# Issuing the key stacks of an attention kernel from ScalarE's DMA queue

### Which function is being tuned?

```python
def reference(x, ctx, mask, Wq, bq, Wk, bk, Wv, bv, lut, gate_idx, up_idx, down_idx):
    # attention: t = layernorm(x), s = ctx, both (B, 256, 512)
    q = einsum('oc,bct->bot', Wq, t) + bq[None, :, None]
    k = einsum('oc,bcs->bos', Wk, s) + bk[None, :, None]
    v = einsum('oc,bcs->bos', Wv, s) + bv[None, :, None]
    # split in 16 heads of 16
    dot = einsum('bhdt,bhds->bhts', q, k) / sqrt(16)
    m = mask[:, :, :, None] * mask[:, :, None, :]
    amap = softmax(m * dot - (1.0 - m) * 1e6) * m
    x = x + einsum('bhts,bhds->bhdt', amap, v).reshape(B, 256, 512)
    # network, 512 -> 1376 -> 512
    y = layernorm(x)
    h = silu(y @ lut[gate_idx].T) * (y @ lut[up_idx].T)
    return x + h @ lut[down_idx].T
```

### What does the change do?

The six DMAs of each key stack are issued by ScalarE, in its own order of instructions, instead of by SyncE after the six of the query stack. In the prologue they stand behind the rounding of the first half's parts; in the turns they stand behind the exponential of turn 1 (second half of the batch) and of turn 33 (first half of the next batch). They wait for the same parts and the same readers, and count on the same semaphore.

```diff
             def stack(b, half, readers):
 
-                for which, (dst, src, parts) in enumerate(((qs, qp, QPART), (ks, kp, KPART))):
-                    sp.wait_ge(parts_rdy, b * 4 + 2 * half + which + 1)
-                    settle(sp, settled)
-                    wait(sp, t_done, readers)
-                    for slot in range(SLOTS):
-                        sp.dma_start(dst[slot * D:(slot + 1) * D, half, :, :],
-                                     src[:, parts[slot], :]).then_inc(stack_in[half], 16)
+                sp.wait_ge(parts_rdy, b * 4 + 2 * half + 1)
+                settle(sp, settled)
+                wait(sp, t_done, readers)
+                for slot in range(SLOTS):
+                    sp.dma_start(qs[slot * D:(slot + 1) * D, half, :, :],
+                                 qp[:, QPART[slot], :]).then_inc(stack_in[half], 16)
...
+            def stack_keys(b, half, readers):
+
+                act.wait_ge(parts_rdy, b * 4 + 2 * half + 2)
+                wait(act, t_done, readers)
+                for slot in range(SLOTS):
+                    act.dma_start(ks[slot * D:(slot + 1) * D, half, :, :],
+                                  kp[:, KPART[slot], :]).then_inc(stack_in[half], 16)
+
...
                         round_part(0, half, which, part)
+                if half == 0:
+                    stack_keys(0, 0, 0)
...
                         act.activation(probs[:, g % 2, i, :], ps_t[:, m % 2, :], ACT.Exp,
                                        scale=0.25).then_inc(exp_done, 1)
+                        if m == 1:
+                            stack_keys(b, 1, b * TURNS)
+                        if not last and m == TURNS // 2 + 1:
+                            stack_keys(b + 1, 0, b * TURNS + TURNS // 2)
```

### What did one profiled run look like?

The page is one execution under the profiler, slowest core; times in us unless marked ns, Lnnn a source line. Parts: engine busy times, 40 slices in busy tenths (PEclk is TensorE's granted clock), DMA queues, the critical chain, the costliest instruction groups (busy, mean ns, idle before and its releaser), DMA issues.

```text
span 357.1 us, 6572 instructions; the slowest of 8 cores (344.9 to 357.1 us)
## 1 busy us (share of the span) xinstructions
PE 294.2 (82%) x2588; PEld 133.8 (37%) x2588; DVE 235.6 (66%) x463; ACT 136.8 (38%) x260; POOL 85.6 (24%) x118
## 2 busy tenths in 40 slices
PE   0078177969998989987983998999989989999896
PEld 0044011314332234322220332223268875688742
DVE  6858499875879787777971889784806655144500
ACT  1011011643565664645660665667761112021100
POOL 7070304221145121544422036110502200000000
PEclk9998655897999999998995899999999999999999
DMA  6859953996156995634898466444212200000001
GB/s 178 171 124 201 265 162 62 199 207 197 39 170 181 245 244 209 212 68 165 216 135 217 154 206 224 142 155 137 64 47 61 89 2 31 29 3 2 1 0 59
DMA packets 21315, 47.04 MB, mean 132 GB/s; under 512 B 5658, under 2 KB 12786, under 8 KB 21284
## 3 DMA queue, kind: packets, MB, share of 16 engines
q0 software_dynamic: 7552, 33.47, 31.2%
q1 hardware_dynamic: 12484, 12.24, 17.7%
q10 hardware_dynamic: 1248, 0.92, 1.4%
HBM read 32.69 MB, written 6.45 MB: 110 GB/s over the span
## 4 chain that ended last, share of the span: by engine, by line
PE 53%; DMA 19%; DVE 11%; SPq 9%; issue 4%; ACT 2%; ACTq 1%; DVEq 0%
PE ps_j L1039 14%; DMA ks<-kp 13%; PE ps_d L1185 8%; PE ps_u L1173 7%; SPq L368 7%; PE ps_g L1173 7%; PE ps_t L1126 6%; PE ps_o L1077 6%; DVE mx L759 5%; DMA bv_b<-bv 4%; PE ps_s L1047 4%; DVE onehot L779 2%; ACT probs L642 1%; DMA qs<-mt 1%; SPq L388 1%
## 5 line engine op out<-in xcount | busy, mean ns | idle before, releaser
L759 DVE TENSOR_REDUCE mx<-ps_s 128x1 f32<-128x512 f32 x128 | 85.4, 686 | 36.7 <-PE ps_s L1047 35.9
L642 ACT ACTIVATE probs<-ps_t 128x512 f32<-128x512 f32 x128 | 73.2, 598 | 39.7 <-PE ps_t L1126 39.7
L1039 PE MATMUL ps_j<-onehot,diag 128*32 128x416 fp8e4 x1280 | 73.7, 352 | 3.1 <-DVE full L727 1.4
L1047 PE MATMUL ps_s<-ks,qs 102*128 102x512 bf16 x128 | 53.3, 437 | 13.3 <-DMA ks<-kp 7.3
L779 DVE TENSOR_SCALAR onehot<-spread,bits 128x832 uint32<-128x832 uint32 x80 | 56.1, 709 | 10.1 <-PE ps_j L1039 10.0
L1126 PE MATMUL ps_t<-qs,ks 104*128 104x512 bf16 x128 | 49.5, 402 | 12.7 <-DMA ks<-kp 11.5
L1039 PEld LDWEIGHTS ps_j<-onehot,diag 128*32 128x32 f16 x1280 | 27.4, 97 | 48.8 <-issue 27.8
L1126 PEld LDWEIGHTS ps_t<-qs,ks 104*128 104x128 bf16 x128 | 11.8, 98 | 66.2 <-ACT probs L642 27.1
L1077 PE MATMUL ps_o<-probs,vt 128*17 128x512 f32 x256 | 35.9, 636 | 0.6 <-ACT probs L642 0.6
L486 POOL DMA_DIRECT2D spread<-word_rows x20 | 11.8, 589 | 101.5 <-DVE onehot L779 59.0
L1173 PE MATMUL ps_g<-xt,w_hi 128*128 128x256 f16 (+1 forms) x176 | 30.0, 273 | 0.7 <-ACT xt L656 0.7
(11 more groups left out here) (109 smaller groups left out, 302.4 us busy)
## 6 DMA issues: line engine op xcount, KB each, us to landing
spread<-word_rows POOLq DMA_DIRECT2D x20, 832.0 KB, 5.7
idx_sb<-idx POOLq DMA_DIRECT2D x20, 416.0 KB, 7.3
word_rows<-words POOLq DMA_DIRECT2D x20, 208.0 KB, 5.7
qs<-qp SPq DMA_DIRECT2D x24, 128.0 KB, 7.0
ks<-kp SPq DMA_DIRECT2D x24, 128.0 KB, 9.8
xn<-x SPq DMA_DIRECT2D x2, 512.0 KB, 7.3
cm<-ctx SPq DMA_DIRECT2D x2, 512.0 KB, 10.7
num<-o_sb SPq DMA_DIRECT2D x32, 32.0 KB
```

Source lines behind the costliest of these rows:

```text
L642: act.activation(probs[:, g % 2, i, :], ps_t[:, m % 2, :], ACT.Exp, scale=0.25).then_inc(exp_done, 1)
L759: dve.tensor_reduce(mx[:, (hb // 4) % 2, col:col + 1], ps_s[:, max_bank(m), :], X, ALU.max).then_inc(mx_done, 1)
L1039: ins = pe.matmul(dst, lhs, rhs, start=start, stop=stop)
L1047: pe.matmul(ps_s[:, max_bank(m), :], qs[0:XROW, half, h, i * P:(i + 1) * P], ks[0:XROW, half, h, :], start=True, stop=True).then_inc(s_don ...
```

### How fast was the old version?

| what | value |
|---|---|
| median time of 3 runs (lowest, highest) | 359.13 us (354.43, 361.34) |
| the profiled execution's own time | 359.98 us |
| its span on the slowest core | 357.1 us |
| mean granted TensorE clock, share of full speed | 0.928 |
| TensorE (PE) busy | 294.2 us, 82% |
| VectorE (DVE) busy | 235.6 us, 66% |
| ScalarE (ACT) busy | 136.8 us, 38% |
| GpSimd's DMA queue (q0) | 7552 packets, 33.47 MB, 31.2% of 16 engines |
| SyncE's DMA queue (q1) | 12484 packets, 12.24 MB, 17.7% |
| ScalarE's DMA queue (q10) | 1248 packets, 0.92 MB, 1.4% |
| query stacks, median from issue to landing | 7.0 us |
| key stacks, median from issue to landing | 9.8 us |

### What was expected?

TensorE's waits for keys capped the gain at 18.8 us, with the DMA engines full where stacks land. Minus 5 for earlier landing and plus 4 for ScalarE's time gave minus 1, so 358 us, range 351 to 364.

### What happened to the run time?

New time over old: 1.0198, so slower.

| what | before | after |
|---|---|---|
| median time of 6 runs (lowest, highest) | 359.15 us (354.43, 361.34) | 364.38 us (362.05, 371.92) |
| the profiled execution's own time | 359.98 us | 362.05 us |
| its span on the slowest core | 357.1 us (core 0) | 359.4 us (core 2) |
| the spans of its eight cores | 344.9 to 357.1 us | 355.3 to 359.4 us |
| granted TensorE clock of that core | 0.928 | 0.937 |

The change made the kernel slower: the ratio of after to before is 1.0198, with a 95% interval of 1.0147 to 1.0249. That it is slower is shown; whether by more or by less than 2% is not. The ratios here leave out disturbed runs, in which one die is slower at a lower clock, so they need not equal the quotient of two medians, and the profiled execution of the kernel before was a mildly disturbed one, with 348.8 and 352.9 us as the medians of its two dies' cores.

The account below looks back on a forecast made before the run.

Parts of the forecast that it names:

- the gain from a second queue: Key stacks get more of the full DMA engines against GpSimd's transfers: 1 to 2 us earlier at first, 3 at fourth; minus 5.
- plus 4 us: ScalarE's issuing time between exponentials, mostly lost at the third stack, with the later keys of the second stack: plus 4.
- the issue would hardly come earlier: Key issue from ScalarE: first stack gains at most 0.5 us, second is 2.7 us later, fourth about the same.
- The price that the forecast put on the later keys of the second stack: Second stack: ScalarE begins the keys 2.7 us later than SyncE; its cost is included, not separately sized, in plus 4.
- The size of a stall: In each of three stacks TensorE, two turns of some 1.7 us ahead, stalls about 2.5 us behind six issues.
- how much of it is hidden: Stalls ahead of second and fourth stack mostly hide in the following wait for keys; at the third most is lost.
- The other way out that the forecast named: Second queue shares well: second and fourth stack waits vanish, first shortens 3 us, about 347 us; faster by over 2%: 0.17.

### Why was the prediction wrong?

**The main cause.** The kernel went from 359.15 to 364.38 us (a ratio of 1.0198) because ScalarE spends about 4 us in a row on issuing six DMAs between two exponentials. TensorE can run only two turns ahead of the exponentials, so it stops. It stopped for 2.2, 2.7 and 3.7 us in the second, third and fourth stack of the slowest core. The kernel before, with six copies of 3.93 us together on ScalarE in the place of the issues and every DMA left on SyncE, took 364.12 us, a ratio of 1.0201 against the 1.0198 of the change. The changed kernel with one issue a turn took 359.65 us, a ratio of 0.9984.

**What failed: the gain from a second queue.** The forecast was 358 us, the sum of minus 5 us for keys that land earlier and plus 4 us for ScalarE's time. The minus 5 came from the thought that a second queue would get the stacks a larger part of the full DMA engines against GpSimd's transfers: 1 to 2 us at the first stack and 3 us at the fourth. In the mean of the eight cores the longest time from issue to landing among the six keys went from 5.7 to 7.0 us at the first stack, and from 13.8 to 13.3 us at the fourth: half a microsecond there, not 3, and within the 12.0 to 14.3 us that it took in the kernels whose keys of that stack were issued by SyncE. The first scores started at 41.0 us against 40.6. With one issue a turn, where the queue stands without the stalls, nothing was gained either. The Trainium skill has a rule for this in "DMA: Bandwidth & Descriptors", section "Issuing engines are not separate DMA queues": DMAs of ScalarE, SyncE and GpSimd run on the same 16 engines and interleave, and a second issuer saves only the time to initiate them. By that rule the term for the landing was zero, and these traces agree.

**What held: the issue would hardly come earlier.** The forecast had the keys of the second stack leave 2.7 us later from ScalarE than from SyncE, and those of the fourth at about the same time. In the traces SyncE began the second stack's keys at 61.49 us, and ScalarE at 63.10; counted from the start of the stack's first turn, in the mean of the cores, that is 2.2 us later, and at the fourth stack it is 0.4 us earlier. At the first, where the forecast allowed 0.5 us at most, ScalarE issued the first key 3.6 us after the first query, SyncE 5.0 us after it; yet the stack's last transfer landed 15.0 us after that query, against 14.4 before. The price that the forecast put on the later keys of the second stack did not come: their last landing was 16.4 us after that stack's first turn began, against 17.0 before, and no core of the changed kernel waited for them.

**The size of a stall came out nearly right, partly by luck.** The forecast had 2.5 us in each of three stacks. Its own figures, 4.3 us of issuing and two turns of 1.7 us in advance, would leave 0.9. Two turns behind the issues grew by 2.3, 2.3 and 3.9 us in the mean of the cores. What sets the size by the timelines is not two turns of 1.7 us but how long ScalarE stood idle there anyway. At the second stack it had waited 0.93 us for TensorE and now stood idle for 3.40, which is 2.5 us more. At the fourth it had worked without a pause, and now stood idle for 4.05. These are the copies behind the exponential of turn 1, before and after:

```profile
173.71 0.52 ACT L637 ACTIVATE w_hi<-ps_j 128x416 f16<-128x416 f32 x1
181.57 0.52 ACT L646 ACTIVATE w_hi<-ps_j 128x416 f16<-128x416 f32 x1 [4.05 <-issue]
```

This is read from two timelines and was not tested by itself.

**What failed as well: how much of it is hidden.** The forecast let the stall hide in the wait for keys at the second and the fourth stack. That was read from one core, the slowest, which waited 3.2, 1.1 and 7.2 us for the keys of the second, third and fourth stack. Over all eight cores these waits of before averaged 0.5, 0.6 and 4.8 us: at the second stack, five cores did not wait for keys at all. So only the fourth could hide a stall of this size, and there 3.1 us came back. With the keys of the fourth stack alone issued by ScalarE the ratio was 0.9997; with those of the second and third alone it was 1.0198.

**Together.** The three growths, 8.4 us in all, less the 3.1 that came back, give 5.3 us for the turns, with no gain against it, and the median moved by 5.2. The forecast had plus 4 and minus 5. The cost was off by 1.3 us, the gain by 5. The ratio of 1.0198 is more than this, some 7 us of 359, and so is the 7.1 us by which cores 0 to 3 end later; the 1.5 us between are not accounted for. The other way out that the forecast named, waits for keys that vanish and a time of 347 us, did come in its first half: the waits for keys in front of `ps_t` vanished. But they vanished because TensorE came later, and not for the second queue: with the six copies on ScalarE and all keys issued by SyncE they were gone as well, but for 0.5 us on one core.

**What is not settled.** That the first stack adds nothing is known only within the interval of 0.9921 to 1.0065 of the kernel in which ScalarE issued that stack alone. And turns 36 to 66 differ by up to 2 us between kernels that issue the same keys from the same engine in them. The wait for the third stack's keys, at turn 44, lies within these turns and differs too: it averaged 0.6 us before, but 2.4 and 2.2 us in the kernels in which ScalarE issued the first or the fourth stack alone. So one execution of a kernel says only roughly how long a stall that wait could hide.

### What carries over to other kernels?

Before DMA issues go to an engine that computes, multiply their number by the time of one issue, take off the time that this engine stands idle at that place, and see whether another engine waits for it: here six issues made 4 us, ScalarE had 0.9 us to spare at one stack and none at another, and TensorE stopped two turns later. If they must go there, put one behind each instruction rather than all in a row. Read the wait that such a change is to remove, or that is to hide its cost, from all cores, since the slowest core of one execution can show twice the mean: here 11.5 us of waits for keys against 5.9.

### What did the runs show of the hardware that was not expected?

- An issue on ScalarE's queue begins while the activation ahead of it still runs: 63.68 for both in the kernel with one issue a turn. At the fourth stack of the changed kernel the first issue even began at 176.73 us, and the exponential that it stands behind at 176.91. A single issue of 0.55 us there left the next activation an idle time of 0.23 us, put down to TensorE, so it cost ScalarE nothing; six in a row took 3.94 us and left 3.40 us idle. The Trainium skill has what such a window is in "Perfetto Trace Analysis", section "What 'DMA-bound' means": the profiled DMA slices of an issuing engine's sequencer are descriptor generation, not data movement. The trace agrees, as the keys of the second stack of the changed kernel landed 8.7 to 9.9 us after their issue, whose six windows together took 3.94 us.
- The time of an issue hardly depends on the engine: the six keys of the second stack took 4.3 us on SyncE before and 3.9 us on ScalarE after in the mean of the cores, those of the fourth 4.4 and 4.5 us.
- TensorE's clock also fell with a stall. After the 3.7 us wait of the fourth stack the `ps_t` matmul took 0.61 us, against 0.39 us before it, and the granted clock was 0.50 for the 4.6 us that followed, that is 1.2 instead of 2.4 GHz, before it rose again. How much of the loss this makes was not measured by itself; the wait for keys in the kernel before was followed by the same 0.61 us at 192.96 us. Two turns from TensorE's timeline of the kernel after:

```profile
178.52 0.39 PE L1139 MATMUL ps_t<-qs,ks 104*128 104x512 bf16 x1
182.63 0.61 PE L1139 MATMUL ps_t<-qs,ks 104*128 104x512 bf16 x1 [3.72 <-ACT probs L651]
```

And its busy time by stretch, ahead of the wait, behind it, and after that (columns as before; the clock is the third number from the end):

```profile
174.00:178.50 4.50, 4.00 (x45) 1.20 (x45) 3.96 (x7) 1.57 (x3) 3.60 (x6) 1.00 0.50 112
182.60:187.20 4.60, 4.57 (x27) 1.03 (x28) 2.13 (x4) 1.88 (x4) 0.74 (x2) 0.50 1.14 141
188.00:192.00 4.00, 4.00 (x60) 1.42 (x50) 3.33 (x6) 2.81 (x7) 0.16 (x1) 1.00 1.17 214
```
